# Two banks swapped, one wait and one normalisation moved, where a causal attention hands over to a six-layer stack

### Which function is being tuned?

```python
x = x + attn0(layernorm(x))        # 16 sequences x 256 tokens x 128, 16 heads of 8, causal, once
y = layernorm(x)                   # what the stack takes in
for i in range(6):                 # the stack
    y = attn_layer(shift_tokens(y), Wqkv[i], ...) + y   # 16 heads of 64, window 32
    y = ffn_layer(shift_tokens(y), ...) + y
x = x + y

def attn_layer(x, Wqkv, qs, ksc, Wo):
    q, k, v = split(x @ Wqkv)
    q, k = l2norm(q) * qs, l2norm(k) * ksc      # sums of squares over 64, then 1/sqrt
    q, k = rotated(q), rotated(k)               # cosine and sine products, added
    return softmax(mask(q @ k.T * 8)) @ v @ Wo
```

### What does the change do?

The first stage's pairs 0/1 and 2/3 change places, so that its value sums lie in banks 2 and 3. TensorE's wait for the last unit's gather, with 44 increments of fill ahead of it, no longer stands ahead of the stack's first `turn_x`; the wait stands ahead of the first K projection, and 22 and 23 increments stand ahead of `turn(n, "k01")` in steps 0 and 1. The last unit's `x1_norm` moves from between the two first sums of squares of step 0 to behind both tiles' sums, and is written with its intermediate values in PSUM (`lnp`) and `scalar_tensor_tensor` for the last operation.

```diff
--- before.py
+++ after.py
@@ -189,8 +189,8 @@
         BY_ACT = ("00", "10", "01", "02")
         BY_DVE = ("11", "12", "20", "30", "31", "32", "21", "22")
 
-        SCORE_BANK = {j: 2 * s for j, s in ((7, 0), (0, 1), (1, 2), (2, 0), (3, 1), (4, 2), (5, 1), (6, 2))}
-        VALUE_BANK = 0
+        SCORE_BANK = {j: 2 * s for j, s in ((7, 1), (0, 0), (1, 2), (2, 1), (3, 0), (4, 2), (5, 0), (6, 2))}
+        VALUE_BANK = 2
 
         TURN = {x: TR[s] for x, s in (("x", 0), ("01", 1), ("qk", 0), ("11", 1), ("12", 0), ("out", 1), ("20", 0), ("02", 1),
                                       ("30", 0), ("31", 1), ("32", 0), ("21", 1), ("22", 0), ("v", 1), ("00", 0), ("10", 1))}
@@ -872,6 +872,20 @@
             def x1_norm(n):
                 normalised(n, xres[:, tiles_of(n), :], x1[:, tiles_of(n), :], b_lnr, b_lnn, s_x, mvb, lwb)
 
+            def last_x1_norm(n):
+                need(dve, b_lnr, 2 * n + 2)
+                v, y, z = lnp[:, 0, :], lnp[:, 1, :], lwb[:, 2, :]
+                dve.tensor_tensor(v, z, z, ALU.mult).then_inc(b_lnn, 1)
+                dve.wait_ge(b_lnn, 3 * n + 1)
+                dve.scalar_tensor_tensor(v, mvb[:, :, 1], EPS, v, ALU.add, ALU.mult).then_inc(b_lnn, 1)
+                dve.wait_ge(b_lnn, 3 * n + 2)
+                dve.scalar_tensor_tensor(y, v, NEWTON, z, ALU.subtract, ALU.mult, reverse0=True).then_inc(b_lnn, 1)
+                dve.wait_ge(b_lnn, 3 * n + 3)
+                for t in range(TILES):
+                    last = dve.scalar_tensor_tensor(xres[:, n * TILES + t, :], x1[:, n * TILES + t, :], mvb[:, t, 0:1],
+                                                    y[:, t:t + 1].broadcast_to([P, DIM]), ALU.subtract, ALU.mult)
+                last.then_inc(s_x, 1)
+
             def a_step(n, par, head, mid, tail):
                 if head:
                     moments(n, a_lnc, xres[:, tiles_of(n), :], stats, mv)
@@ -1089,8 +1103,6 @@
                     gated(n - 3, 2)
                 if now:
                     sum_k(n, 0)
-                    if begin:
-                        x1_norm(SEQS - 1)
                     sum_q(n, 0)
                     cosines(n, 1, 0)
                     floor_norms(n, 0)
@@ -1124,6 +1136,8 @@
                 if two:
                     ln_roots(n - 2)
                     layer_norm(n - 2)
+                if begin:
+                    last_x1_norm(SEQS - 1)
                 if now:
                     inverse_norms(n, 1)
                     over_norms(n, 1)
@@ -1392,9 +1406,6 @@
                 first = static and u == 0
                 begin = isinstance(n, int) and n == 0
                 loaded = 16 * (layer + 1)
-                if begin:
-                    fill(pe, i_fill, 44)
-                    pe.wait_ge(a_oe, SEQS)
                 if now:
                     turn_x(n)
                 if one:
@@ -1421,6 +1432,8 @@
                     if first:
                         pe.wait_ge(d_wk, loaded)
                     need(pe, s_x, SEQS + n - 3)
+                    if begin:
+                        pe.wait_ge(a_oe, SEQS)
                     project(n, "K", "00", par)
                     fill(pe, i_fill, 2)
                 if one:
@@ -1495,6 +1508,8 @@
                     output(n - 2, 1, 1)
                 if one:
                     project(n - 1, "V", "01", old)
+                if n < 2:
+                    fill(pe, i_fill, (22, 23)[n])
                 if now:
                     need(pe, s_n0, 2 * n + 1)
                     turn(n, "k01")
```

### What does the profiler show before the change?

One profiled execution on the slowest core, in us unless ns is written; L12 is line 12 of the kernel. 1 busy time (PEld: TensorE's weight loads), 2 busy tenths in 40 slices (PEclk: granted clock), 3 DMA queues, 4 the chain that ended last, 5 costly groups with the idle time before them and its releaser, 6 DMA issues.

```text
span 3198.4 us, 128703 instructions
## 1 busy us (share of the span) xinstructions
PE 3120.5 (98%) x51488; PEld 2274.6 (71%) x51488; DVE 2874.1 (90%) x5656; ACT 2792.6 (87%) x5313; POOL 2683.4 (84%) x1798
## 2 busy tenths in 40 slices
PE   8999699999999999999999999999999999999996
PEld 5777467777677777777777777777777777777775
DVE  6999789999999999899999999999999999999994
ACT  5777489999999999899999999999999999999994
POOL 2000299999999999999999999999999999999992
PEclk9999899999999999999999999999999999999998
DMA  2000011111221112211112211112211112211112
GB/s 71 1 0 0 0 28 42 39 36 38 62 55 37 35 41 51 55 43 39 42 42 54 52 41 42 40 36 54 58 42 38 35 39 63 55 36 35 41 42 55
DMA packets 127301, 128.93 MB, mean 40 GB/s; under 512 B 62380, under 2 KB 75824, under 8 KB 126832
## 3 DMA queue, kind: packets, MB, share of 16 engines
q1 hardware_dynamic: 123232, 112.38, 14.4%
q10 hardware_dynamic: 3600, 9.50, 0.9%
HBM read 19.04 MB, written 2.10 MB: 7 GB/s over the span
## 4 chain that ended last, share of the span: by engine, by line
PE 95%; DVE 1%; DMA 1%; issue 1%; ACT 1%; POOL 0%; SPq 0%; ACTq 0%; DVEq 0%; POOLq 0%
PE ps L1325 30%; PE ps L1351 11%; PE ps L1360 10%; PE ps L1373 9%; PE ps L1341 9%; PE ps L1317 9%; PE ps L1383 5%; PE ps L1181 3%; PE ps L1173 2%; PE ps L1170 2%; PE ps L1193 1%; PE ps L1166 1%; PE ps L1206 1%; PE ps L1301 1%; PE ps L1294 1%
## 5 line engine op out<-in xcount | busy, mean ns | idle before, releaser
L1325 PE MATMUL ps<-Wqkv,xsT 128*128 128x512 f32 x2304 | 1084.7, 600 | 7.8 <-DMA Wqkv<-ffn_Wqkv 3.4
L458 POOL TENSOR_TENSOR area<-area,tab 128x512 f32<-128x512 f32 x768 | 961.3, 1283 | 44.6 <-ACT area L646 44.0
L1325 PEld LDWEIGHTS ps<-Wqkv,xsT 128*128 128x128 f32 x2304 | 400.8, 191 | 350.4 <-issue 241.4
L480 POOL TENSOR_TENSOR area<-area,lsum 128x1024 f32<-128x1024 f32 x192 | 365.8, 1905 | 132.2 <-DVE lsum L944 130.4
L465 POOL TENSOR_TENSOR area<-area 128x1024 f32<-128x1024 f32 x192 | 451.3, 2377 | 0.5 <-DVE area L1003 0.5
L646 ACT ACTIVATE area<-ps 128x512 f32<-128x512 f32 x768 | 444.2, 594 | 7.4 <-PE ps L1325 7.1
L465 POOL TENSOR_TENSOR AQb<-AQb,area 128x1024 f32<-128x1024 f32 x192 | 450.1, 2366 | 0.1
L651 ACT ACTIVATE area<-area 128x1024 f32<-128x1024 f32 x384 | 396.5, 1065 | 0.0
L1351 PE MATMUL ps<-Wo,area 128*128 128x128 f32 x3072 | 368.5, 278 | 0.5 <-ACT area L696 0.5
L473 POOL TENSOR_TENSOR area<-area,inv 128x1024 f32<-128x1024 f32 x192 | 361.6, 1906 | 3.9 <-DVE inv L989 3.9
L1351 PEld LDWEIGHTS ps<-Wo,area 128*128 128x128 f32 x3072 | 350.2, 192 | 9.3 <-ACT area L696 0.6
(11 more groups left out here) (124 smaller groups left out, 6551.2 us busy)
## 6 DMA issues: line engine op xcount, KB each, us to landing
BD<-area SPq DMA_DIRECT2D x1440, 64.0 KB
Wqkv<-ffn_Wqkv ACTq DMA_DIRECT2D x12, 512.0 KB, 4.7
x2s<-x2s SPq DMA_DIRECT2D x96, 56.0 KB, 2.1
Wo<-ffn_Wo SPq DMA_DIRECT2D x6, 512.0 KB, 4.9
Wqkv<-ffn_Wqkv ACTq DMA_DIRECT2D x12, 256.0 KB, 3.1
W<-ffn_W SPq DMA_DIRECT2D x6, 341.0 KB
x2s<-x2s SPq DMA_DIRECT2D x96, 7.5 KB, 3.2
x2s<-x2s SPq DMA_DIRECT2D x96, 0.2 KB, 2.5
```

The source lines that it names most:

```text
L458: pool.tensor_tensor(b4[:, :, here], q4[:, :, there], s4[:, :, here], ALU.mult).then_inc((s_bq, s_bk)[j], 1)
L480: pool.tensor_tensor(p3, p3, lsum[:, 1, :].unsqueeze(2).broadcast_to([P, HEADS, 2 * WIN]), ALU.mult).then_inc(s_pn, 1)
L1325: mm(home(kind + part), xsT[:, par, t * P:(t + 1) * P], Wqkv[:, w0:w0 + 512], start=True, stop=True).then_inc(done, 1)
```

### How fast was the old version?

| what | us |
|---|---|
| median of 3 runs | 3202.72 (3200.12 to 3204.0) |
| profiled execution, its own time | 3200.21 |
| span of the profiled execution | 3198.4 |
| PE (TensorE) busy | 3120.5 (98%) |
| DVE (VectorE) busy | 2874.1 (90%) |
| ACT (ScalarE) busy | 2792.6 (87%) |
| POOL (GpSimd) busy | 2683.4 (84%) |
| last value sums of the first stage begin (PE) | 363.02 |

### Did it help?

New time over old: 0.9967, so close to no change.

| | before | changed |
|---|---|---|
| median of 6 runs, us | 3203.36 (3197.24 to 3205.61) | 3192.93 (3187.27 to 3196.82) |
| ratio, with its 95% interval | | 0.9967 (0.9954 to 0.9979) |
| profiled execution, own time, us | 3200.21 | 3196.37 |
| span of the profiled execution, us | 3198.4 | 3194.6 |
| last value sums begin (PE), us | 363.02 | 367.06 |

In the changed kernel the lines of VectorE's stack and of TensorE are 14 higher (L1308 is L1294 of before, L1339 is L1325, L1220 is L1206).

The account below looks back on a forecast made before the run. The prediction took TensorE, busy 98%, to set the pace over the span, but idle at the handover. It summed 6.7 + 3.9 - 0.5 = 10.1 us, so 3192.5 us, range 3187 to 3200.

Parts of the forecast that it names:

- time saved at the handover reaches the end: TensorE idles at the handover from first stage to stack; its start there carries every later step, so savings reach the end.
- the idle 6.09 us ahead of the first turn: TensorE between last value sums and stack's first turn: 4.8 us after the gather read as 44 increments, about 0.14 us each.
- this first term: Handover, first turn to last output projection: turn begins near 366.0 instead of 371.91, gain taken as 6.7 us.
- 5.8 (clock down): First term with the old spacing, 5.05 us from turn to output projection: projection at 371.1 instead of 376.96, gain 5.8 us.
- 7.6 us (clock up, bound by the divided sums): First term if projections take less than 3.54 us: the divided sums, ready at 369.3, bound the gain at 7.6 us.
- The normalisation, 3.9 us: Step 0 sums on VectorE: normalisation held up by GpSimd delays them; with sums first, GpSimd's 3.90 us idle goes.
- The increments moved to step 1: 23 increments ahead of step 1's turn: 3.2 us, mostly under TensorE's running projection and wait for GpSimd; 0.5 us taken off.
- the swap of banks: First stage's banks change places: a relabelling, claimed to cost nothing.
- The way in which it could have been slower: Shifted TensorE code puts late instructions into busy stack steps, guessed 0.15 us for each of 96 units: 3207; slower chance 0.06.

### Why the prediction came out

The main cause of the measured 10.4 us is the handover from the first stage to the stack, where the first turn of K comes 11.4 us sooner after the last value sums (34.78 us before, 23.39 after), in three parts that add up to this turn: 6.53 us from the bare increments that no longer stand ahead of the stack's first turn, 0.95 us from the moved wait and the swapped banks, 3.92 us from the normalisation. The moved wait needs the swapped banks: in the kernel before the turned input and the first Q projections go to banks 0 and 1, from which the gather still reads.

- That time saved at the handover reaches the end, though TensorE is 98% busy over the span: held, as far as the scatter lets it be seen. The 11.4 us are still 11.35 us at 600 us and 7.85 us at the last matmuls of the one pair of profiles; the medians of six runs each say 10.4 us.
- That the idle 6.09 us ahead of the first turn were mostly the 44 increments and not the wait for the gather: held. With only the increments taken away the turn began 0.06 us after the gather's end; with the 44 increments put back ahead of the turn in the changed kernel TensorE idled 5.94 us behind the value sums, as before. The sequencer's records show one each 0.151 us, for an estimate of 0.14 from the idle time alone; they began 0.8 us before the value sums had ended.
- The size of this first term, the increments and the wait taken from ahead of the first turn, was put at 6.7 us, between 5.8 (clock down) and 7.6 us (clock up, bound by the divided sums): it was 7.48 us at the K projection (7.55 at the output projection). The choice of the middle was the miss. Without the idle time the clock was not lowered, the four Q matmuls took 1.95 us in place of 3.54, and the projection then waited 0.25 us for the divided sums. The same is seen with only the increments taken away: the turn came 4.73 us sooner, the output projection 6.53 us.
- The normalisation, 3.9 us, from its being held up by GpSimd and GpSimd's own wait of 3.90 us behind it: held, measured 3.92 us. In the form with PSUM tiles at its old place it took 1.3 us in place of 7.3 and the whole 3.9 us came; in the old form at the new place it took 7.1 us, and 3.9 us came too in step 0. The Trainium skill ("GPSIMD Engine Reference", Key points) has GpSimd share its SBUF interfaces with VectorE, in contention with VectorE instructions in a 2-port perf mode or with two SBUF inputs. The trace agrees: operations with two SBUF inputs took 2.27, 2.26 and, the squaring of the new form, 1.54 us while GpSimd worked, those with one input in PSUM 0.17 us. The three held up ended at 387.23, 389.53 and 390.42 us, within 0.03 us of the end of the GpSimd operation beside each.
- The increments moved to step 1, taken as 0.5 us off: they cost nothing here. The gain goes from 11.40 to 11.24 us, but it is down to 11.25 before the first of the 23 is issued, in the six projections of step 1, of which 2.5 us are at the lower clock instead of 2.2. The last of the 23 is issued at 417.31 us, and the turn waits for GpSimd's scaling (1.57 us of idle time, as before with 1.51) and begins at 417.73.
- That the swap of banks costs nothing: not run alone. From 35 us on, when the clock is up in both, the first stage takes the same time in the two profiles to 0.01 us (they are 4.04 us apart at 35 us and at the last value sums).
- The way in which it could have been slower, code shifted so that late instructions fall into busy steps, at a guessed 0.15 us a unit: it did not occur here, but it is real, in pauses of another kind and of about that size. One increment less in the changed kernel made a second pause of 1.4 to 2.0 us in each of five layers, its stack 10 us longer (2646.2 against 2636.1) where the guess comes to 14.4 us, and the time 3200.78 us, 2.6 us from the kernel before, with no difference shown. The gain of the change hangs on 45 increments where 44 were.

The sum was 10.1 us with terms of 6.7, 3.9 and 0.5; the handover gave 7.5, 3.9 and nothing to take off, 11.4 us, of which 11.25 were left in step 1, and the medians 10.4 us with an interval of 6.7 to 14.7 (0.21% to 0.46% of 3203). The closeness of 3192.5 to the measured 3192.93 is partly luck: the terms were 1.3 us low together, and the medians themselves move by some 3 us (before: 3200.29 to 3203.37 in four sets).

### What carries over to other kernels?

An idle time whose named releaser ended long before the engine went on can be time in the engine's own queue: look there for bare semaphore or padding instructions, and put padding where the engine waits anyway. Where an operation of a few elements takes 2 us on VectorE while GpSimd works, try one operand in PSUM; here that was enough, without a new place. After any edit to straight-line code on TensorE, count its instructions against the kernel before and look for pauses at the same place of each layer; compare two profiles from an event near the change, not by their spans.

### What did the runs show of the hardware that was not expected?

A bare semaphore increment on TensorE takes 0.151 us at the sequencer, with the array idle; 44 of them take 6.8 us and held a matmul for 6.1 us after the one ahead of it had ended.

One instruction more or less in TensorE's code moved five pauses of 1.4 to 2.1 us, at matmuls 8000 apart, in or out of a stretch of scores. All kernels, before and after included, have another pause at a place 750 or 751 matmuls earlier (1.16, 1.30, 1.49, 0.94 and 0.34 us in the profile of before; in one kernel it is missing in one of the five layers). All 59 pauses of both places in the ten profiles end 1.2 to 1.6 us after an instruction packet of 16,384 bytes has landed, which marks them as waits for instructions. The packet of the second place starts 0.8 to 1.6 us ahead of the first of the 128 score matmuls in all five layers of the eight kernels without the second pause, and 0.1 to 0.8 us behind it in all five layers of the two kernels with it. The Trainium skill ("Runtime: NRT & Kernel Launch", Instruction fetch mechanics) has each engine refill its instructions in blocks of 16 KiB, with the cost mostly hidden. The packets agree, 391 in each profile; the cost is not hidden where these pauses stand. Why a single instruction less moves the start of this packet so far is open.

The point at which the clock is first granted in full, 25 to 27 or 33 to 35 us, changes from one profiled execution to the next; the later ones begin the last value sums of the first stage 3.3 to 4.1 us later than the kernel before.
